# Mamba phase: input products of six states by scaling turned blocks and turning them back, and sixteen C products on GpSimd

## The edit

For six of the sixteen states (0, 3, 6, 9, 12, 15) GpSimd no longer forms the input product. Instead TensorE turns dt·x once for each half step so that positions lie on the partitions (`turn_dtx`), ScalarE copies it to SBUF (`dtx_copy`) and, for each turned slot, scales it with a column of the turned B (`scale_inputs`, four activations of 128x256); TensorE turns the scaled blocks back into the PSUM bank that held the decay (`turn_inputs`), and the decay itself goes to SBUF (`pda`). The scan reads its input from PSUM and its decay from SBUF in these slots. Sixteen C products instead of eight are on GpSimd. B rows are kept for the ten plain states only; slot orders, semaphore counts and the loads' places follow.

```diff
+    TURNED = (0, 3, 6, 9, 12, 15)
+    PLAIN = tuple(i for i in range(S) if i not in TURNED)
+    NB, NT = 2 * len(PLAIN), 2 * len(TURNED)
...
-    bb = sb("bb", [P, S, CH])
+    bb = sb("bb", [P, NB // 2, CH])
+    dxt = sb("dxt", [P, HK, 4, P])
+    pda = sb("pda", [P, 2, HK, CH])
+    bt = sb("bt", [P, 2, 4, S])
...
-    C_ON_POOL = (3, 5, 7, 9, 15, 17, 19, 28)
+    C_ON_POOL = (1, 4, 5, 7, 8, 10, 11, 12, 14, 17, 18, 20, 23, 26, 27, 28)
...
-    PE_CONV, PE_Z, PE_OUT, PE_XP = ((0, 1), (2, 3), (7, 8), (9, 10)), (1, 4, 11, 12), ((13, 14), (16, 17)), (18, 19)
-    PE_DT, PE_X = (21, 21, 22, 22), (26, 27, 28, 29)
+    PE_CONV, PE_Z, PE_OUT, PE_XP = ((0, 1), (2, 3), (7, 8), (9, 10)), (1, 4, 11, 12), ((14, 15), (16, 17)), (18, 19)
+    PE_DT, PE_BT, PE_X, PE_XT = (21, 21, 22, 22), 23, (26, 27, 28, 28), (29, 13)
...
-    ACT_DT, ACT_X = (22, 22, 23, 23), (27, 28, 29, 30)
+    ACT_DT, ACT_BT, ACT_X = (22, 22, 23, 23), 24, (27, 28, 29, 29)
+    ACT_XT = ((30, 30), (13, 14))
...
-    RES_AT, SPLIT_AT, DTADD_AT, DTX_AT = 22, 24, (25, 0), (27, 2)
-    LENT = 2 * (SILU_AT + 1) + 1
+    RES_AT, SPLIT_AT, DTADD_AT, DTX_AT = 22, 24, (25, 0), (26, 2)
+    LENT, LENT_AT, LENT_FREE = 31, 14, 16
...
+            def turn_dtx(s, h, kk):
+                j, k, name = (s.nj, s.k + 1, "xt0") if h == 0 else (s.j, s.k, "xt1")
+                pe.wait_ge(dtx_ready, ONE + k * 2 + h + 1)
+                pe.wait_ge(p_free, ONE + use(s, name, kk) + 1)
+                for tb in range(4):
+                    last = pe.transpose(bank(s, name, kk)[:, tb * P:(tb + 1) * P], dtx[:, j, HK * h + kk, tb * P:(tb + 1) * P], ident[:, :])
+                last.then_inc(p_ready, 1)
...
+            def turn_inputs(s, q, kk):
+                j, k, r = (s.j, s.k, q) if q < SLOTS else (s.nj, s.k + 1, q - SLOTS)
+                e = 2 * r + kk
+                pe.wait_ge(b_scaled, ONE + k * NT + turned_before(r) + 1)
+                if e == LENT:
+                    pe.wait_ge(p_free, ONE + use(s, "lent", 0) + 1)
+                else:
+                    pe.wait_ge(scanned, ONE + k * SLOTS * 2 + exp_after(e) + 1 + 4)
+                for tb in range(4):
+                    last = pe.transpose(decay(s, q, e)[:, tb * P:(tb + 1) * P], hh[:, r % RING, kk, tb * P:(tb + 1) * P], ident[:, :])
+                last.then_inc(p_ready if e == LENT else b_turned, 1)
...
                         spread_c(s, q - C_LAG)
+                    turning = is_turned(q + 1) and (q + 1 < SLOTS or s.front)
+                    if turning:
+                        turn_inputs(s, q + 1, 0)
...
+                    if turning and q != LENT_AT:
+                        turn_inputs(s, q + 1, 1)
                     if first:
                         accumulate(s, q - SUM_LAG)
...
+                    if is_turned(r):
+                        i = turned_before(r)
+                        last = [x for x in range(-SLOTS, SLOTS) if is_turned(x)][NT + i - 2]
+                        if kk == 0:
+                            act.wait_ge(scanned, at_least_one(ONE + k * SLOTS * 2 + 2 * last + 2 + 4))
+                        act.activation(pda[:, i % 2, kk, :], dt[:, j, blk, :], ACT.Exp,
+                                       scale=amat[:, j, blk, state_of(r):state_of(r) + 1]).then_inc(pda_ready, 1)
                     else:
                         act.wait_ge(scanned, ONE + k * SLOTS * 2 + exp_after(e) + 1 + 4)
...
+            def scale_inputs(s, q):
+                j, k, r = (s.j, s.k, q) if q < SLOTS else (s.nj, s.k + 1, q - SLOTS)
+                act.wait_ge(summed, ONE + k * SLOTS + r + 1)
+                for tb in range(4):
+                    last = act.activation(hh[:, r % RING, :, tb * P:(tb + 1) * P], dxt[:, :, tb, :], ACT.Identity,
+                                          scale=bt[:, j, tb, state_of(r):state_of(r) + 1])
+                last.then_inc(b_scaled, 1)
+
+            def dtx_copy(s, h, kk):
+                k = s.k + 1 if h == 0 else s.k
+                ps = take(s, f"xt{h}", kk)
+                if kk == 0:
+                    act.wait_ge(b_scaled, ONE + k * NT + turned_before(S * h))
+                act.activation(dxt[:, kk, :, :].rearrange("p t c -> p (t c)"), ps, ACT.Copy).then_inc(p_free, 1)
...
-                    if q + 1 < SLOTS or s.front:
+                    if q == LENT_FREE:
+                        lent_free(s)
+                    if not is_turned(q + 1) and (q + 1 < SLOTS or s.front):
                         decays(s, q + 1)
...
+                    if is_turned(q + 2) and (q + 2 < SLOTS or s.front):
+                        decays(s, q + 2)
+                        scale_inputs(s, q + 2)
...
-                    if q + B_AHEAD < SLOTS or s.front:
+                    if not is_turned(q + B_AHEAD) and (q + B_AHEAD < SLOTS or s.front):
                         input_part(s, q + B_AHEAD)
...
+                    if is_turned(q):
+                        dve.wait_ge(pda_ready, ONE + s.k * NT * 2 + 2 * turned_before(q) + kk + 1)
+                        if e == LENT:
+                            dve.wait_ge(p_ready, ONE + use(s, "lent", 0) + 1)
+                        else:
+                            dve.wait_ge(b_turned, ONE + s.k * (NT * 2 - 1) + banks_before(q, kk) + 1)
+                        a, x = pda[:, turned_before(q) % 2, kk, :], decay(s, q, e)
+                    else:
+                        dve.wait_ge(da_ready, ONE + s.k * NB * 2 + 2 * plain_before(q) + kk + 1)
+                        a, x = decay(s, q, e), h
...
-                    dve.tensor_tensor_scan(h, a, h, state[:, s.j, q % S, blk:blk + 1], ALU.mult, ALU.add).then_inc(scanned, 1)
+                    dve.tensor_tensor_scan(h, a, x, state[:, s.j, q % S, blk:blk + 1], ALU.mult, ALU.add).then_inc(scanned, 1)
```

More of the change, by code:

```diff
@@ L908, in mamba_phase, with is_turned, plain_before, turned_before @@
     RING = 8
+    TURNED = (0, 3, 6, 9, 12, 15)
+    PLAIN = tuple(i for i in range(S) if i not in TURNED)
+    NB, NT = 2 * len(PLAIN), 2 * len(TURNED)
+    def is_turned(r):
+        return r % S in TURNED
+    def plain_before(r):
+        return sum(not is_turned(i) for i in range(r))
+    def turned_before(r):
+        return sum(is_turned(i) for i in range(r))
+    def state_of(r):
+        return len(PLAIN) + TURNED.index(r % S) if is_turned(r) else PLAIN.index(r % S)
     win = sb("win", [P, 2, 2, 8 * P])
@@ L954, in mamba_phase @@
     B_AHEAD, C_LAG, SUM_LAG = 3, 2, 4
[L956 removed]
+    C_ON_POOL = (1, 4, 5, 7, 8, 10, 11, 12, 14, 17, 18, 20, 23, 26, 27, 28)
     C_ON_DVE = tuple(q for q in range(SLOTS) if q not in C_ON_POOL)
[L959 to L960 removed]
+    PE_CONV, PE_Z, PE_OUT, PE_XP = ((0, 1), (2, 3), (7, 8), (9, 10)), (1, 4, 11, 12), ((14, 15), (16, 17)), (18, 19)
+    PE_DT, PE_BT, PE_X, PE_XT = (21, 21, 22, 22), 23, (26, 27, 28, 28), (29, 13)
     ACT_CONV, ACT_Z, ACT_OUT, ACT_XP = (2, 4, 9, 11), (3, 5, 12, 13), (16, 18), 20
[L962 removed]
+    ACT_DT, ACT_BT, ACT_X = (22, 22, 23, 23), 24, (27, 28, 29, 29)
+    ACT_XT = ((30, 30), (13, 14))
     SILU_AT, PART2_AT, SOFT_AT = 14, 23, (23, 24)
     TAKE_AT, PE_BACK, GATE_AT, FREE_AT = (18, 3), ((23, 24), (5, 6)), ((25, 26), (6, 7)), ((25, 26), (6, 7))
[L965 to L966 removed]
+    RES_AT, SPLIT_AT, DTADD_AT, DTX_AT = 22, 24, (25, 0), (26, 2)
+    LENT, LENT_AT, LENT_FREE = 31, 14, 16
+    SP_C = tuple(0 if i < 2 else C_ON_POOL[i - 2] + C_LAG + 1 for i in range(len(C_ON_POOL)))
+    SP_U, SP_BC, SP_OUT, SP_B = 17, 21, 20, (21, 23, 26, 29)
+    B_PARTS = ((0, 3), (3, 6), (6, 8), (8, 10))
     N_CONSTS = 11
@@ L974, in order @@
             names += [("z", e) for e in range(K) if PE_Z[e] == q]
+            names += [("xt1", kk) for kk in range(HK) if PE_XT[1] == q]
+            names += [("lent", 0)] if q == LENT_AT else []
             names += [("out", h) for h in range(2) if tail and PE_OUT[h][0] == q]
@@ L977, in order @@
             names += [("dt", e) for e in range(K) if front and PE_DT[e] == q]
+            names += [("bt", 0)] if front and q == PE_BT else []
             names += [("back0", kk) for kk in range(HK) if PE_BACK[0][kk] == q]
             names += [("x", e) for e in range(K) if later and PE_X[e] == q]
+            names += [("xt0", kk) for kk in range(HK) if front and PE_XT[0] == q]
         return {name: i for i, name in enumerate(names)}
     BEGIN = ([("first", e) for e in range(K)] + [("conv", e) for e in range(K)] + [("x", e) for e in range(K)] +
-             [("xp", 0)] + [("dt", e) for e in range(K)])
+             [("xp", 0)] + [("dt", e) for e in range(K)] + [("bt", 0)] + [("xt0", kk) for kk in range(HK)])
     USES, FIRST_USES = len(order(True, True, True)), len(order(False, True, True))
@@ L1045, in decay, with at_least_one, banks_before @@
         if e == LENT and q < SLOTS:
-            return bank(s, "z", K - 1)
+            return bank(s, "lent", 0)
         return ps_da[:, OWN.index(e) % 3, :]
-    def behind_lent(s, *name):
```

(93 more changed lines are left out.)

39 lines of the change are left out of this document (23 added, 16 removed).

## What the kernel has to compute

```python
B, L, D = (4, 2048, 256)          # as run here: B, L = 2, 4096
DI, DS, DR, K = (512, 16, 16, 4)
...
dt = jax.nn.softplus(jnp.einsum('blr,dr->bld', dt, dt_proj_w) + dt_proj_b)
A = -jnp.exp(A_log)
dA = jnp.exp(dt[..., None] * A)
dBx = dt[..., None] * Bm[:, :, None, :] * xc[..., None]

def step(h, inp):
    dA_t, dBx_t, C_t = inp
    h = dA_t * h + dBx_t
    y = jnp.einsum('bds,bs->bd', h, C_t)
    return (h, y)
h0 = jnp.zeros((Bsz, DI, DS), x.dtype)
_, ys = jax.lax.scan(step, h0, (dA.transpose(1, 0, 2, 3), dBx.transpose(1, 0, 2, 3), Cm.transpose(1, 0, 2)))
y = ys.transpose(1, 0, 2) + xc * Dp
y = y * jax.nn.silu(z)
```

## The kernel as it stood

| What | Value |
|---|---|
| Time, median of three runs (lowest to highest) | 7389.06 us (7387.01 to 7393.9) |
| The profiled execution's own time | 7398.29 us |
| Its span in the profile | 7396.2 us |
| Mean granted TensorE clock, share of full speed | 0.914 |
| TensorE matmul busy | 6294.4 us (85%) |
| VectorE busy | 6136.6 us (83%) |
| GpSimd busy | 6095.1 us (82%) |
| ScalarE busy | 4533.7 us (61%) |

### Its profile

How to read it: one execution, slowest core, us unless ns; L and a number is a source line. 1 busy time by engine, 2 the same in 40 slices (tenths; PEclk the granted TensorE clock), 3 DMA queues, 4 the chain that set the end, 5 groups by cost and what they waited for, 6 DMA issues and landing times. The chain is left out here.

```text
span 7396.2 us, 168489 instructions
## 1 busy us (share of the span) xinstructions
PE 6294.4 (85%) x57540; PEld 4374.4 (59%) x57540; DVE 6136.6 (83%) x8266; ACT 4533.7 (61%) x6735; POOL 6095.1 (82%) x4049
## 2 busy tenths in 40 slices
PE   8799999999999848888888888888888887683996
PEld 6667777677777624555555555555555555453885
DVE  5488988898899739999999999999999999572663
ACT  2278888888888626666666666666666665221332
POOL 3489999999999619999999999999999998334665
PEclk9899999999999868989988989989998897896998
DMA  2411011001100241122122122122122211442223
GB/s 82 111 27 26 6 26 26 20 13 26 26 6 13 78 165 64 61 76 73 55 76 72 56 77 77 54 74 78 59 67 77 67 61 44 137 142 96 79 78 108
DMA packets 245185, 473.21 MB, mean 64 GB/s; under 512 B 89052, under 2 KB 150168, under 8 KB 223600
## 3 DMA queue, kind: packets, MB, share of 16 engines
q1 hardware_dynamic: 227696, 426.13, 18.3%
q10 hardware_dynamic: 10880, 25.28, 0.9%
q0 software_dynamic: 6144, 15.93, 0.7%
HBM read 344.15 MB, written 107.23 MB: 61 GB/s over the span
## 5 line engine op out<-in xcount | busy, mean ns | idle before, releaser
L1587 DVE TENSOR_TENSOR_SCAN hh<-mb_ps_da,state,hh 128x512 f32<-128x512 f32 x2016 | 2455.4, 1272 | 81.3 <-POOL hh L1510 58.5
L1510 POOL TENSOR_TENSOR hh<-dtx,bb 128x1024 f32<-128x1024 f32 x1024 | 2402.4, 2371 | 125.6 <-PE mb_ps_y L1214 117.1
L704 POOL TENSOR_TENSOR p_lo<-p_turned 128x512 bf16<-128x512 f32 x2048 | 2055.5, 1039 | 133.7 <-ACT p_turned L681 78.8
L1378 ACT ACTIVATE mb_ps_da<-dt,amat 128x512 f32<-128x512 f32 x2016 | 1374.2, 686 | 1017.2 <-DVE hh L1587 1004.2
L1214 PEld LDWEIGHTS mb_ps_y<-ident,hh 128*128 128x128 f32 x8192 | 1003.7, 149 | 720.4 <-issue 340.3
L1214 PE MATMUL mb_ps_y<-ident,hh 128*128 128x128 f32 x8192 | 1154.1, 288 | 276.9 <-POOL hh L1516 224.4
L718 DVE TENSOR_SCALAR_CACHE_REDUCE prob<-ps_s 128x1024 f32<-128x1024 f32 x1024 | 1246.3, 1217 | 62.5 <-PE ps_s L609 62.5
L675 ACT ACTIVATE prob<-prob,nmx 128x1024 f32<-128x1024 f32 x1024 | 1171.3, 1144 | 19.2 <-DVE nmx L723 19.2
L1594 DVE TENSOR_TENSOR hh<-hh,mb_ps_c 128x1024 f32<-128x1024 f32 x768 | 925.5, 1205 | 120.5 <-PE mb_ps_c L1201 119.9
L681 ACT ACTIVATE p_turned<-ps_t 128x512 f32<-128x512 f32 x1280 | 737.0, 597 | 362.4 <-PE ps_t L622 362.2
L634 PE MATMUL ps_o<-v,p_turned 128*128 128x129 bf16 x8192 | 876.3, 223 | 7.1 <-issue 4.5
(11 more groups left out here) (247 smaller groups left out, 8476.0 us busy)
## 6 DMA issues: line engine op xcount, KB each, us to landing
bb<-mb_bc SPq DMA_DIRECT2D x128, 1024.0 KB, 4.7
cc<-mb_bc SPq DMA_DIRECT2D x256, 256.0 KB, 3.2
mb_u<-u SPq DMA_DIRECT2D x32, 512.0 KB, 4.5
m_dirs<-dtx SPq DMA_DIRECT2D x32, 512.0 KB, 8.3
ex_w<-in_L_ffn_w SPq DMA_DIRECT2D x16, 1024.0 KB, 7.4
xbuf<-ml_zero SPq DMA_DIRECT2D x16, 645.0 KB, 7.5
ex_xr<-xbuf SPq DMA_DIRECT2D x40, 258.0 KB, 2.8
ybuf<-ex_ys SPq DMA_DIRECT2D x40, 256.0 KB, 2.2
```

What stands on the lines that cost most here:

```text
L704: pool.tensor_tensor(lo[:, k, ms, :], pt[:, k, ms, :], hi_view[:, k, ms, 1::2], ALU.subtract).then_inc(lo_ready, 1)
L1378: act.activation(decay(s, q, e), dt[:, j, blk, :], ACT.Exp, scale=amat[:, j, blk, r % S:r % S + 1]).then_inc(da_ready, 1)
L1510: pool.tensor_tensor(hh[:, r % RING], dtx[:, j, half(r // S)], bb[:, r % S, :].unsqueeze(1).broadcast_to([P, HK, CH]), ALU.mult).then_inc( ...
L1587: dve.tensor_tensor_scan(h, a, h, state[:, s.j, q % S, blk:blk + 1], ALU.mult, ALU.add).then_inc(scanned, 1)
```

## Forecast, written ahead of the run

VectorE, GpSimd and ScalarE were to end near 95 us a Mamba step, with TensorE not counted as the bound. With waiting, 104.5 us instead of 109.5 us, 32 times, saves 160 us: 7,230 us, range 7,100 to 7,400.

## Timing with the edit

The edit cost 5.8% of the run time.

The kernel after takes 7823.53 us (median of four runs, 7812.83 to 7832.09), before 7391.48 us: a ratio of 1.0583, with a 95% interval of 1.0564 to 1.0601. It is slower by 432 us.

A forecast was written before the change was run, and what follows sets the result against it.

The forecast's parts named there:

- The busy times: Mamba phase, per step: GpSimd 95.3 us, VectorE 95.5 us, ScalarE 95.5 us, TensorE near 105 us.
- 8 C products: Mamba phase, per step: moved from VectorE at 1.21 us each to GpSimd at 2.36 us; VectorE loses 9.6 us.
- 48 scalings: ScalarE, per Mamba step: 256 elements each, estimated at 0.42 us, 20 us together.
- some 9 us of waiting: Mamba step: more waiting as ScalarE loses its slack; 104.5 us taken, against busy sums near 95 us.
- ScalarE's burst of table loads and SiLUs: ScalarE, Mamba phase: activation-table and SiLU burst now delays scalings, transposes and scans; no separate size given.
- TensorE's sum of about 105 us: TensorE, per Mamba step: 112 more transposes, about 16 us, less 8 spreads; not counted as the bound.
- The rival: Mamba step: in-order ScalarE waits on scans before decays, 95.5 + 16 = 111.5 us, 7,453 us; chance of slower 0.22.
- The forecast's sum without new waiting: Mamba phase: with the idle time of before, a step takes 100 us, saving 300 us in all.

## Looking back

### Why the prediction was wrong

**The busy times came out as summed.** The forecast took 12 input products from GpSimd, gave it 8 C products, and put 48 scalings on ScalarE. It had 95.3 us a step busy for GpSimd (its terms give 95.2; measured 95.6), 95.5 for VectorE (97.5), 95.5 for ScalarE (92.8) and about 105 for TensorE (104.8). Four scalings take 1.69 us in the trace, 0.42 us each, as was estimated between a 12-element and a 512-element activation. By the Trainium skill, "ScalarE: Activation LUTs", section "What ACT_TABLE_LOAD costs", an activation takes 186 ns plus 0.833 ns an element, 93 ns more for a per-partition scale, and neighbours overlap by 93 ns, which is an estimate of 0.49 us each and 0.40 us apart for 256 elements. The trace agrees: 494 ns each, four in 1.69 us.

**The step that failed is the waiting.** The forecast added some 9 us of waiting to those 95.5 us ("I take 104.5 us a step"). A step takes 124.1 us, of which VectorE waits 26.6 us, 4.4 us before. So the 8 us of VectorE work that the change saves a step are paid back nearly three times over by 22 us of new waiting.

Two steps of the working beneath it failed as well. The forecast named ScalarE's burst of table loads and SiLUs as what would delay scalings, transposes and scans. The waiting does not gather there: in the 20 us from the start of each of 16 such bursts VectorE idles 4.7 us, and 20 us of an average stretch have 4.3 us. And TensorE's sum of about 105 us was left out as a bound, though the 104.5 us taken for a step lie below it. TensorE was busy 104.8 us a step, and its waiting for ScalarE rose from 1.1 to 15.8 us a step.

**The main cause of the slowdown is that the input of a turned slot now passes two engines that work in order, ScalarE and TensorE, and that the added work there holds up whatever stands behind it.** It was shown from both ends:

- With three of four scalings left out the kernel took 7,452 us instead of 7,824 us (single runs here; four of the whole change lie within 0.25%). With the same early signal to TensorE, but three activations of equal length put back behind it, it took 7,772 us. So 321 us hang on the amount of work in ScalarE's queue (perhaps some 100 us of it through TensorE's granted clock, 0.93 and 0.90 of full speed in the two), and 51 us on how soon the scaled block is signalled. With the early signal TensorE waited 160 us for scaled blocks, not 363 us, but turned scans still waited 487 us (504 us): TensorE stood for other copies of ScalarE instead, 167 us of a stretch of 1,980 us where it was 81 us.
- With TensorE's turning back left out (scans at their old length) it took 7,538 us: 285 us hang on that hop, its transposes and the waiting for them together.
- With both cuts it took 7,328 us, 496 us less than the whole change and less than the 7,391 us of the kernel before. The cuts overlap by 161 us, which fits two ends of one chain in part; another limit that takes over behind both cuts would look alike.

That ScalarE is busy for only 92.8 of 124.1 us does not acquit it. It waits 726 us in the program in front of plain decays, for the scan that frees a PSUM bank, and so cannot use that time for work that stands later in its queue; then 1.3 us of decays and 1.7 us of scalings come in one stretch, and saved states, copies and the next decays come after. GpSimd's waits for saved states rose from 33 to 346 us, with twice as many products that need them. Setting the scalings one slot sooner did not help (7,872 us, against 7,824 us): turned scans waited 128 us less, plain scans 98 us and C products 88 us more.

**The rival was named, and priced too low.** The strongest way to the other side was ScalarE in order, waiting on scans, with a third of its 37 idle us kept: 16 us a step, 111.5 us, 7,453 us. A third of 37 us is 12 us, which would give 107.8 us a step and no loss at all; the 16 us are over two fifths. ScalarE kept 31.3 us a step. The forecast judged each engine by its own sum and gave the exchange between them 9 us and a chance of 0.22.

**The eight C products were rightly counted as a gain.** With them put back on VectorE the kernel took 8,164 us, so moving them gains 340 us, with slot orders laid out for sixteen products on GpSimd; the forecast had 9.6 us of VectorE time a step, 307 us. That the two lie so near is in part luck: with the products back VectorE still idled 27.6 us a step, and its C products waited 452 us for TensorE's spreads and saved states, where they waited 253 us. The loss came with the six turned states.

**What stays open.** The forecast's sum without new waiting was 7,389 - 300 = 7,089 us. The two cuts bring the kernel to 7,328 us; how the remaining 240 us divide between the last quarter of the scalings, the turning of dt·x, the other copies and the slot orders was not tried. Nor was TensorE's own work parted from the wait for it: without the turning back a step was 10.1 us shorter and TensorE busy for 11.8 us less, so that a TensorE too full explains these 285 us as well as the wait does. It does not explain the 321 us: TensorE's instructions were the same there, and their busy time differed by 3.2 us a step, 102 us in all.

### What to carry to other kernels

When engines work in order and most are nearly full, the price of moving work to an idle engine lies in what stands behind it in that engine's queue, not in the idle share: here ScalarE was idle 37 us of 109.5 us, and 36 short activations a step still cost 321 us. Count the engines a result passes and how many slots ahead each can run; with three PSUM banks for two blocks a slot, the decays ran one and a half slots ahead, and a stretch of 3 us was enough to stop the scans. A change of order inside one queue may only move the wait, as the one tried here did.

### What the runs showed of the hardware that was not expected

A scan with decay and input both in SBUF is as fast as one with a PSUM operand where no GpSimd product runs as it starts, and far slower beside one. In the order of time, from the kernel that let the turned scans read the ring (start, length, engine, instruction, count):

```profile
4772.50 2.45 DVE L1736 TENSOR_TENSOR_SCAN hh<-pda,state,hh 128x512 f32<-128x512 f32 x2
...
4773.99 3.11 POOL L1646 TENSOR_TENSOR hh<-dtx,bb 128x1024 f32<-128x1024 f32 x1 [1.84 <-PE mb_ps_y L1244]
...
4781.48 2.36 POOL L1652 TENSOR_TENSOR hh<-hh,cc 128x1024 f32<-128x1024 f32 x1 [0.20 <-ACT state L1505]
...
4782.99 5.16 DVE L1736 TENSOR_TENSOR_SCAN hh<-pda,state,hh 128x512 f32<-128x512 f32 x2
4783.80 3.27 POOL L1646 TENSOR_TENSOR hh<-dtx,bb 128x1024 f32<-128x1024 f32 x1
```

Two scans took 2.45 us when GpSimd started its product only during the second of them; that product took 3.11 us instead of 2.36 us. Where a product was still running as the first scan started (until 4783.84) and the next followed at once, the two scans took 5.16 us and that next product 3.27 us. Over the program such scans took 2,444 ns on average, against 1,271 ns with the input in PSUM, and that kernel took 8,424 us. The Trainium skill, "SBUF — State Buffer", section "SBUF: two separate sides", states that a VectorE operation with two SBUF inputs and a GpSimd operation that reads SBUF take a shared port pair exclusively, and that the one that comes later waits. The trace agrees, with the lengths above. The trip through PSUM that TensorE makes for the turned inputs is therefore not idle: it keeps one operand of the scan out of SBUF.
